# The last head's expert outputs: gates applied to the context instead of to the outputs, weight offsets without assertions, low parts of the output weights between value tiles

### Which function is being tuned?

```
q = einsum('bsd,hpd->bhsp', x, q_w); k = einsum('bsd,hpd->bhsp', x, k_w)     # 8 heads, P = 128
xv = einsum('bsd,hedp->bshep', x, v_w)                                       # 8 experts a head
v = einsum('bshep,bshe->bhsp', xv, gate_v)                                   # two gates of eight are not 0
att = softmax(q k^T / sqrt(P)); ctx = einsum('bhqk,bhkp->bqhp', att, v)
weighted = ctx[:, :, :, None, :] * gate_o[..., None]
out = x + einsum('bshep,hepd->bsd', weighted, o_w)
```

### Which lines change?

Three edits. First, the last head: its gates (64 numbers a token) are turned once by TensorE, stored to a small DRAM buffer, and loaded again as rows that all 128 partitions share, four loads of 512 KB ahead of the last stores of head 6's outputs and four after them. VectorE multiplies the context (transposed, f32) with the eight gates of a tile into 128x1024, ScalarE makes the f16 high part and VectorE the low part; TensorE then sums all experts of a tile in one bank with 24 matmuls, and VectorE adds the bank to the residual once. Second, the register with the weight offset is taken over with its bounds given. Third, in the steps of all heads the low parts of the output weights come after value tiles 1 and 3 instead of between the q and k banks, the first additions of gathered rows come after value tiles 8 and 11 instead of 5 and 7, and in the last step the output weights are split earlier.

```diff
+            sp.wait_ge(acc_free, ACC_FREE["gc",] + 1)
+            sp.dma_start(gate_dram, gates_turned).then_inc(gate_stored, 16)
+            def load_gates(t):
+                if t < 4:
+                    sp.wait_ge(gate_stored, 16)
+                    sp.wait_ge(ow_lo, 2 * FH)
+                else:
+                    sp.wait_ge(prod_ready, t - 3)
+                sp.dma_start(gate_b[t % 4], gate_dram[t * E:(t + 1) * E, :].partition_broadcast(P))\
+                    .then_inc(ld_gates[t % 4], 16)
...
                 for n in range(ST // 2):
+                    if last and n == 8:
+                        for t in range(4):
+                            load_gates(t)
                     put_rows(h - 1, n)
...
                 for m in range(4):
                     take_qk(h, m)
-                    if m % 2:
-                        out_weights_low(h - 1, o_hl, m // 2)
                 for n in range(2 * NT):
...
                     take_values(h, n)
+                    if n in (1, 3):
+                        out_weights_low(h - 1, o_hl, n // 2)
...
-                    if not first and n in (5, 7, 14, 15):
-                        add_rows(h - 2, (5, 7, 14, 15).index(n))
+                    if not first and n in (8, 11, 14, 15):
+                        add_rows(h - 2, (8, 11, 14, 15).index(n))
                 for i in range(SG):
                     take_out(h - 1, 4 * i + 3)
+                    if last:
+                        if i in (1, 2):
+                            out_weights_low(h, o_hl_last, i - 1)
+                        if i in (0, 3):
+                            for t in ((4, 5), (6, 7))[i // 3]:
+                                add_rows(h - 2, t)
+                        if i == 4:
+                            gate_context(0)
+                        if i == 5:
+                            gate_context(1)
+                            gated_low(0)
+                        continue
...
+            def gate_context(t):
+                dve.wait_ge(ld_gates[t % 4], 16 * (t // 4) + 16)
...
+                c = ctxT[:, t * P:(t + 1) * P].unsqueeze(1).broadcast_to([P, E, P])
+                dve.scalar_tensor_tensor(out=prod[t % 2], in0=c, scalar=ASCALE * ASCALE * WSCALE, in1=gate_b[t % 4],
+                                         op0=ALU.mult, op1=ALU.mult).then_inc(prod_ready, 1)
+            def gated_low(t):
+                dve.wait_ge(gated_hi, t + 1)
+                dve.tensor_tensor(gated[1][t % 4], prod[t % 2], gated[0][t % 4], ALU.subtract).then_inc(gated_lo, 1)
             def last_tile(t):
-                for e in range(5):
...
-                    dve.scalar_tensor_tensor(out=xres[:, t, :], in0=accb(acc_bank("qk", t * E + e))[:, :],
-                                             scalar=gate_last[:, t, e:e + 1], in1=xres[:, t, :],
-                                             op0=ALU.mult, op1=ALU.add).then_inc(acc_free, 1)
+                if t + 2 < NT:
+                    gate_context(t + 2)
+                if t + 1 < NT:
+                    gated_low(t + 1)
                 add_rows(FH - 2, t)
                 dve.wait_ge(rows_added, (FH - 2) * NT + t + 1)
-                dve.wait_ge(parts_ready, t + 1)
-                dve.tensor_tensor(xres[:, t, :], xres[:, t, :], scaled_out[:, t % 2, 0], ALU.add).then_inc(tile_done, 1)
+                dve.wait_ge(acc_ready, acc_at("out", FH - 1, t) + 1)
+                dve.scalar_tensor_tensor(out=xres[:, t, :], in0=accb(acc_bank("qk", t))[:, :],
+                                         scalar=1.0 / (WSCALE * ASCALE), in1=xres[:, t, :],
+                                         op0=ALU.mult, op1=ALU.add).then_inc(acc_free, 1)
...
-                return [pe.snap(r) for r in offsets]
+                return [pe.snap(r, min_val=0, max_val=(E - 1) * D) for r in offsets]
...
-            def last_output(t, e):
+            def last_output(t):
...
+                pe.wait_ge(gated_lo, t + 1)
+                bank = accb(acc_bank("qk", t))
+                for e in range(E):
+                    for a, b in ((0, 0), (0, 1), (1, 0)):
+                        last = pe.matmul(bank[:, :], gated[a][t % 4][:, e, :], o_hl_last[b][:, e, :],
+                                         start=(e == 0 and (a, b) == (0, 0)), stop=(e == E - 1 and a == 1))
                 last.then_inc(acc_ready, 1)
```

More of the change, by code:

```diff
@@ L78 @@
 xl212 xv01 xh210 xl213 xl210 xl211 rt02 sl0 gl1 gz0 tv00 sg1 tv02 qk1 tv01 xv03 rt10 eqk1 xv10 tv03 xv12 tv10
-rt11 xv04 xv06 tv12 qk3 rt12 sl1 rk xv13 gz1 eqk3 nt tv04 bs rb wh0 tv06 xv07 tv13 wl0 xv05 tv07 xv11 wh1 tv05
-wl1 xv14 tv11 hs tv14 xv15 hm he hr hn xv16 tv15 ht te xv17 tv16 hc0 wh2 tv17 hc1 wl2
+rt11 xv04 xv06 tv12 qk3 rt12 sl1 rk xv13 gt gz1 eqk3 nt tv04 bs rb wh0 tv06 xv07 tv13 gc wl0 xv05 tv07 xv11 wh1
+tv05 wl1 xv14 tv11 hs tv14 xv15 hm he hr hn xv16 tv15 ht te xv17 tv16 hc0 wh2 tv17 hc1 wl2
 """
@@ L94, in acc_entries @@
         return [("rn",), ("ra",)]
+    if x[0] == "gt":
+        return [x]
     return [x] if x[0] in ("k", "v", "q", "wo", "w", "lg", "ps", "pb", "wout", "gl", "qk", "xv") else []
@@ L108 @@
 TB_EVENT = {x: n for n, x in enumerate(y for y in FRONT if y[0] in ("x", "s", "pt") or y[0] == "at" and y[2] == 3)}
-ACC_FREE = rank("ev", "res", "lm", "pse", "pq", "eqk", "tv", "nt", "rb")
+ACC_FREE = rank("ev", "res", "lm", "pse", "pq", "eqk", "tv", "nt", "rb", "gc")
 ACC_TAKEN = rank("ek", "eq", "wc", "pk", "sg")
@@ L114 @@
 LAST_USE = {"k": "ek", "q": "eq", "v": "ev", "w": "wc", "lg": "lm", "ps": "pse", "pb": "pk", "gl": "sg", "qk": "eqk",
-            "xv": "tv", "rn": "nt", "ra": "rb", "x": "xl", "s": "ss", "ab": "al", "pt": "pu"}
+            "xv": "tv", "rn": "nt", "ra": "rb", "gt": "gc", "x": "xl", "s": "ss", "ab": "al", "pt": "pu"}
 def last_use(e):
@@ L183, in perceiver_kernel @@
 def perceiver_kernel(nc, x, ctx_t, wk, wv, wq, wo, wqkv_t, wout_t, sel_v_t, sel_o_t,
-                     qk_t, v_w, o_w, bq, bk, bv, bo, bout, temp, route_scale, out, rows_dram, outs_dram):
+                     qk_t, v_w, o_w, bq, bk, bv, bo, bout, temp, route_scale, out, rows_dram, outs_dram, gate_dram):
     ctx = ExitStack()
@@ L298, in perceiver_kernel @@
         ctx_rows = words(r_w, 24 * KB, N).rearrange("p (t d) -> p t d", t=NT)
-        ctx_last = [half_view(r_w, 24 + 2 * z, (N,), "p (n) -> p n") for z in range(2)]
+        ctxT = words(r_w, 24 * KB, N)
+        gates_turned = words(r_pt, 800, P)[0:NT * E]
+        gate_b = [words(r_stage, 4 * KB * k, E * P).rearrange("p (e n) -> p e n", e=E) for k in range(4)]
+        prod = [words(r_mid, 4 * KB * k, E * P).rearrange("p (e n) -> p e n", e=E) for k in range(2)]
+        gated = [[half_view(xt_split, 4 * k + 2 * z, (E, P), "p (e n) -> p e n", e=E) for k in range(4)]
+                 for z in range(2)]
         rows_sorted = words(r_mid, 0, ST * P).rearrange("p (j d) -> p j d", j=ST)
@@ L302, in perceiver_kernel @@
         back = r_qk[:, :].rearrange("p (t s n) -> p t s n", t=NT, s=2)
-        scaled_out = words(r_mid, 0, 2 * 3 * D).rearrange("p (a e n) -> p a e n", a=2, e=3)
         v_head = words(r_w, 28 * KB, NT * P).rearrange("p (t d) -> p t d", t=NT)
@@ L341, in perceiver_kernel @@
         rows_turned, rows_hi, rows_lo = sem("rows_turned"), sem("rows_hi"), sem("rows_lo")
-        out_taken, last_lo, parts_ready, tile_done = (sem("out_taken"), sem("last_lo"), sem("parts_ready"),
-                                                      sem("tile_done"))
+        out_taken = sem("out_taken")
+        last_gates, gate_stored = sem("last_gates"), sem("gate_stored")
+        ld_gates = [sem(f"ld_gates{k}") for k in range(4)]
+        prod_ready, gated_hi, gated_lo = sem("prod_ready"), sem("gated_hi"), sem("gated_lo")
         ident_ready, consts_ready, spread_ready = sem("ident_ready"), sem("consts_ready"), sem("spread_ready")
@@ L488, in step @@
                 for n in range(ST // 2):
+                    if last and n == 8:
+                        for t in range(4):
+                            load_gates(t)
                     put_rows(h - 1, n)
+                if last:
+                    for t in range(4, NT):
+                        load_gates(t)
                 if not last:
@@ L498, in _ @@
             for t in range(NT):
-                sp.wait_ge(tile_done, t + 1)
+                sp.wait_ge(acc_free, LAST_FREE + t + 1)
                 sp.dma_start(out_v[t], xres[:, t, :]).then_inc(out_stored, 16)
@@ L655, in gather @@
                         .then_inc(rows_back[t], 16)
[L657 to L663, removed]
             def normalise(h):
@@ L697, in _ @@
                 gather(FH - 2, t)
-                last_part(t)
         @block.scalar
@@ L869, in take_context @@
                 if is_head(h, FH - 1):
-                    act.activation(ctx_last[0][:, f * HALF:(f + 1) * HALF], ctxb(f)[:, :], ACT.Copy, scale=ASCALE)\
-                        .then_inc(ctx_free, 1)
```

(75 more changed lines are left out.)

### Where does the old version spend its time?

One profiled execution on the slowest core, in us unless ns is written; L12 is line 12 of the kernel. 1 busy time (PEld: TensorE's weight loads), 2 busy tenths in 40 slices (PEclk: granted clock), 3 DMA queues, 4 the chain that ended last, 5 costly groups with the idle time before them and its releaser, 6 DMA issues.

```text
span 935.8 us, 17959 instructions
## 1 busy us (share of the span) xinstructions
PE 841.1 (90%) x6576; PEld 401.6 (43%) x6577; DVE 635.4 (68%) x1240; ACT 309.9 (33%) x422; POOL 364.7 (39%) x363
## 2 busy tenths in 40 slices
PE   7899778689858999989999999999999999997774
PEld 3455444336424445445345444444534544452221
DVE  4544745877968565387767768658776776878656
ACT  5834645335002123312512422331251242133221
POOL 2623632320000704542633753473273375302444
PEclk9999979779979999999999999999999999999788
DMA  9231060000000353971993695397289359526322
GB/s 339 91 136 38 4 193 1 1 0 1 1 0 1 133 182 111 353 254 57 314 352 90 215 345 202 110 346 252 63 303 361 90 210 348 184 87 209 99 67 79
DMA packets 56106, 145.55 MB, mean 156 GB/s; under 512 B 7536, under 2 KB 10608, under 8 KB 54000
## 3 DMA queue, kind: packets, MB, share of 16 engines
q1 hardware_dynamic: 42928, 106.98, 31.8%
q0 software_dynamic: 12544, 36.71, 12.9%
q10 hardware_dynamic: 576, 1.05, 0.3%
HBM read 89.67 MB, written 55.05 MB: 155 GB/s over the span
## 4 chain that ended last, share of the span: by engine, by line
PE 65%; DVE 12%; DMA 9%; issue 6%; POOL 4%; ACT 3%; SPq 1%; DVEq 0%; ACTq 0%; POOLq 0%
PE bank L1488 39%; PE bank L1790 13%; DMA r_stage<-o_w 7%; PE bank L1805 3%; PE bank L1771 2%; POOL rows_dram L640 2%; DVE r_w L1334 1%; PE bank L1757 1%; PE bank L1530 1%; ACT r_w L853 1%; PE bank L1576 1%; DMA r_v<-qk_t 1%; POOL r_mid L661 1%; PE bank L1560 1%; DVE r_v L1317 1%
## 5 line engine op out<-in xcount | busy, mean ns | idle before, releaser
L1488 PE MATMUL bank<-r_split,xt_split 128*128 128x512 f16 x1536 | 347.0, 382 | 5.5 <-DVE r_w L1334 5.5
L1488 PEld LDWEIGHTS bank<-r_split,xt_split 128*128 128x128 f16 x1536 | 150.7, 99 | 176.5 <-issue 11.1
L1334 DVE SCALAR_TENSOR_TENSOR r_w<-bank,gate_h,r_w 128x128 f32<-128x128 f32 x448 | 156.8, 350 | 57.6 <-PE bank L1488 43.6
L640 POOL DMA_INDIRECT rows_dram<-r_w,r_pt x112 | 136.0, 1214 | 148.3 <-ACT r_w L873 103.2
L653 POOL DMA_INDIRECT r_qk<-outs_dram,r_pt x112 | 120.5, 1076 | 104.9 <-DVE r_pt L1381 41.8
L1790 PE MATMUL bank<-r_w,r_mid 128*128 x504 | 128.2, 381 | 2.3
L1488 PE MATMUL bank<-xt_split,r_v 128*128 128x512 f16 x384 | 86.3, 385 | 2.4 <-DVE r_w L1334 2.0
L1790 PEld LDWEIGHTS bank<-r_w,r_mid 128*128 128x128 f16 x504 | 48.5, 96 | 78.7 <-issue 50.8
L1805 PE MATMUL bank<-r_split,r_w 128*128 128x512 f16 x192 | 55.0, 443 | 22.1 <-DVE xres L1442 21.7
L1281 DVE SCALAR_TENSOR_TENSOR r_w<-r_stage,r_w 128x2048 f16<-128x2048 f32 x14 | 32.3, 2310 | 47.6 <-ACT r_w L853 47.6
L878 ACT ACTIVATE r_mid<-bank 128x512 f16<-128x512 f32 x42 | 25.0, 597 | 104.7 <-PE bank L1771 104.7
(11 more groups left out here) (206 smaller groups left out, 1003.7 us busy)
## 6 DMA issues: line engine op xcount, KB each, us to landing
outs_dram<-r_w SPq DMA_DIRECT2D x42, 512.0 KB
outs_dram<-r_mid SPq DMA_DIRECT2D x42, 512.0 KB
r_stage<-v_w SPq DMA_DIRECT2D x8, 2048.0 KB, 8.7
r_stage<-o_w SPq DMA_DIRECT2D x8, 2048.0 KB, 9.7
r_v<-qk_t SPq DMA_DIRECT2D x8, 512.0 KB, 9.4
xres<-x SPq DMA_DIRECT2D x2, 1024.0 KB, 12.4
out<-xres SPq DMA_DIRECT2D x8, 256.0 KB, 3.7
rows_dram<-r_w,r_pt POOLq DMA_INDIRECT x112
```

The lines of the kernel that those rows point to most:

```text
L640: pool.indirect_dma_start(rows_dram, bass.IndirectOffsetOnAxis(ap=pos_now[:, n:n + 1], axis=0), ctx_rows[:, t, :], None).then_inc(rows_sca ...
L1334: ins = dve.scalar_tensor_tensor(out=v, in0=part, scalar=scale, in1=v, op0=ALU.mult, op1=ALU.add)
L1488: last = pe.matmul(bank[:, 0:width], stat(a, k), mov(b, k), start=(k == 0 and (a, b) == (0, 0)), stop=(k == KD - 1 and a == 1))
```

### How fast was the old version?

| what | value |
|---|---|
| time, median of three | 932.9 us |
| profiled execution: its own time, its span | 937.63 us, 935.8 us |
| TensorE busy (matmul) | 841.1 us, 90% |
| VectorE, ScalarE, GpSimd busy | 635.4, 309.9, 364.7 us |
| chain that ended last, by engine | PE 65%, DVE 12%, DMA 9%, issue 6% |
| mean granted TensorE clock | 0.953 |
| first matmul of the last head's outputs | 851.1 us |
| from there, in 860 to 920 us: PE busy of each 20 us | 13.93, 14.33, 14.32 us |
| granted clock in these three windows | 0.83 |

### What did the forecast say?

The prediction took TensorE to bound the heads, with VectorE setting the pace in the last one. Its terms, 29 + 9 + 9 = 47 us less, gave 886 us, range 870 to 906.

### Faster or slower?

Change in run time: -5.6%.

The changed kernel took 880.4 us (median of four runs, 879.4 to 882.1) against 933.2 us for the kernel before (930.5 to 934.0): a ratio of 0.944, 95% interval 0.942 to 0.947, 52.8 us less. The prediction was 886 us.

A forecast was written before the change was run, and what follows sets the result against it.

The forecast's parts named there:

- The last head: Last stage, 84.7 us before: 6 us start, 8 x 5.4 us matmuls, 3 us stalls, 3.5 us end; 29 us less.
- VectorE's gated additions: In the last head VectorE sets the pace: TensorE stands 21.7 us waiting for its gated additions.
- the second: Output tiles of the other heads: dropping an 18 ns sequencer assertion per matmul, 504 matmuls, gives 9 us less; arithmetic stays.
- The third step: Before the scores, TensorE's waits for q and k banks (8.3 us) and a low part (5.5 us) mostly go: 9 us less.

### Why was the prediction right in its size and wrong in several of its steps?

The main cause of the 52.8 us is two things of about equal weight. With the new last head alone the kernel took 905.8 us, about 27 us less. With the two edits to the other heads on top it took 880.4 us, 25.4 us less again. Of those the new order alone brought about 10 us (895.7 us), and the bounds pay only on top of it: without assertions but with the low parts and the first additions where they were, the kernel took 912.9 us.

The last head: the prediction gave 29 us, and in the profiled executions the stage got 25.8 us shorter (84.7 to 58.9 us). Its terms were 6 us until the first tile is split (measured 5.9), 43.2 us of matmuls (45.1), 3 us of stalls (4.7) and 3.5 us for the end (3.2 from the last matmul). VectorE's work of a tile was put at 4.6 us and is 1.22 + 1.22 + 0.75 + 0.75 + 0.69 = 4.6 us, so TensorE sets the pace after the start. The matmuls run on: the last 144 took 32.9 us, 0.229 us each, where the stage of before had 55.0 us for 192, at a granted clock of 0.83. In the stage of before TensorE waited 2.7 us a tile, and behind one of these waits, of 2.9 us, the granted clock was 0.50 from 866 to 868 us and 1.00 from 869 to 871 us. The Trainium skill ("TensorE: Matmul & The Clock Gate", section "HAM oscillation — how this bites in real kernels") tells of the same pattern, there with waits for DMA of about 3 to 5 us, each followed by a stretch at the slower clock. The trace agrees as to the pattern, with waits of at most 3.1 us.

What the prediction said of the cause was too simple. It named VectorE's gated additions, but VectorE was busy only 11.72 of 20 us in that stage. The chain of waits shows a loop through four engines for each tile of 10 us: TensorE 4.6 us, ScalarE 0.7, GpSimd's sum 2.9, then VectorE, which had to wait for that sum before it could free the next tile's first bank. Putting VectorE's last addition off by one tile, with no arithmetic less, took 7.8 us off the kernel before. The change takes both the additions and the loop away, and the forecast of the new stage was added up from the new work alone, so the size came out right although the cause was wrong.

The step that failed most clearly is the second, "I count 9 us less" for the assertions, taken as a term of its own. It failed twice. Its size was 18 ns for each of 504 assertions; but the sequencer also lost one register instruction of about 50 ns a tile, together 105 ns on each of 168 tiles, 17.6 us. The sequencer held these tiles back: their weight loads stood idle 50.8 us with nothing to wait for that the profile shows, and 6.8 us after the change. The matmuls fell from 0.254 to 0.222 us each, 128.2 to 112.0 us in all, and putting the assertions back into the changed kernel cost 15.3 us. And it isn't a term of its own. In the kernel before, with the bounds alone, the time was 936.4 us, ratio 1.002 (1.000 to 1.004). The output stages shrank as they should, but the load of the output weights stands behind the stores of those outputs, on DMA engines that were full at the end of the stage (a busy share of 0.99 before). Its median time from issue to landing grew from 9.7 to 11.5 us, and in the head looked at it landed 13.4 us after the stage's end instead of 10.5 us. VectorE, with the low part of those weights ahead of the q and k banks in its queue, held the banks that much longer: the waits before the scores grew from 8.3 to 21.7 us, and all six stretches of 72 matmuls behind them ran slowed, one of them at a granted clock of 0.79, where two had before.

The third step, 9 us for the waits that the new order takes away, came out near its size: with the assertions still in, the order brought 10.1 us (905.8 to 895.7 us), give or take the 7 us by which the first of these times is uncertain. But one of its two sources was misread, so part of this is luck. The 5.5 us that it counted as a wait for a low part of the weights are a wait for the gating of a value tile at 275 us, ahead of all sorted output tiles. The change doesn't touch it, and it was 5.5 us before and after. What the order took away was the wait for the q and k banks (8.3 us in the kernel before, 6.9 us with the last head's change alone) and the slowed matmuls behind it where there were any (2.7 us in the kernel before). Without the assertions the same order is worth 32.5 us (912.9 to 880.4 us), since it is what turns a faster output stage into time. The slack shows why: in the changed kernel the load still lands 13.6 us after the stage's end, but the first low part stands behind value tile 1 in VectorE's queue, 17.2 us after the stage's end, so nothing waits for the load there and the q and k banks come free ahead of it. Two edits that the prediction added up at 18 us brought 25.4 us, and with 27.4 us from the last head where 29 were forecast that gives 880.4 where 886 was said.

### What carries over to other kernels?

When an engine in front of a stage gets faster, look at the transfer that the next stage needs: if it is queued behind this stage's stores and the DMA engines are full, the gain can come back as a wait, and only slack for the engine that consumes it in program order (here, moving that consumer's work behind the q and k banks and the first value tiles) keeps the gain. Where matmuls follow each other more slowly than the same matmuls elsewhere in the kernel (here 0.254 against 0.226 us), count all of a tile's sequencer instructions together, not one kind of them. Before adding up two gains, ask whether the second needs the first: here the bounds were worth nothing without the new order and 15.3 us with it. Before naming the busiest engine as the pace of a stage, read the chain over one whole period: a loop through several engines can be the limit with none of them full.

### What did the runs show of the hardware that wasn't expected?

Leaving out the bounds of a register cost more than the assertions: 504 assertions of 18 ns and 168 register instructions of about 50 ns made a tile of three 512-column matmuls take 0.76 instead of 0.67 us. At a granted clock of 1.00, with their weight loads beside them, 24 matmuls of 512 columns took 5.18 us in the chain of waits of the kernel before, 216 ns each. The Trainium skill ("TensorE: Matmul & The Clock Gate", section "Back-to-back issue gap") states two figures for 512 columns: N/2.4 + 2.5 ns, that is 216 ns, as the gap of a single matmul in isolation, and about 131 ns in a sustained stream of weight loads and matmuls. This stream is of the second kind, and took the first figure; here the measurement decides.

A wait of TensorE of 3.2 us was followed by 8.3 us at a mean granted clock of 0.79 and by 1.6 us of lost time (17.31 against 15.71 us for 72 matmuls). How long the wait was didn't decide on this alone: one of 1.84 us was followed by 17.40 us for 72 matmuls, while one of 3.05 us and one of 0.4 us were each followed by 15.71 us.

Two passes of VectorE over 128x1024, f32 in and f32 or f16 out, took 1.22 us each whether or not the gathers ran beside them. In the last stage of the kernel before, five of the sixteen 128x512 additions of gathered rows by VectorE took 1.05 to 1.65 us instead of 0.75 us. GpSimd's own additions ran beside all five, but also beside some that weren't slowed; the reason isn't shown.
